# A recommendation tower on one core: twelfth feature looked up by one-hot matmuls, four gathers fewer

### Which function is being tuned?

```python
e = jnp.stack([tbl_0[ids[:, 0]], ..., tbl_25[ids[:, 25]]], axis=1)      # 512 x 26 x 128
all_emb = jnp.concatenate([bottom_output[:, None, :], e], axis=1)       # 512 x 27 x 128
gram = jnp.einsum('bfd,bgd->bfg', all_emb, all_emb)
z = gram[:, _TRIU_I, _TRIU_J]                                           # 351 pairs
h = jnp.concatenate([z, bottom_output], axis=1)
h = jnp.maximum(h @ W_top1 + b_top1, 0.0)                               # 479 -> 512
h = jnp.maximum(h @ W_top2 + b_top2, 0.0)                               # 512 -> 256
y = h @ W_top3                                                          # 256 -> 1
```

### What does the change do?

Feature 25 (1250 rows) moves from the gathered list to the hot list, which then has twelve; 14 features and 56 gathers remain. The batches of transposes follow from `NG`: for each tile 4, 4, 3, 2 and 1 in place of 4, 4, 3, 3 and 1. The sixth pair of hot features, which held one, holds two. The entries of `PACE` are counted anew; those for the fifth pair product and for layer 1's third and fourth counts go.

```diff
-ONEHOT = [1, 2, 3, 5, 7, 16, 18, 19, 20, 22, 24]
+ONEHOT = [1, 2, 3, 5, 7, 16, 18, 19, 20, 22, 24, 25]
...
-ORS = [8] * 10 + [10]
+ORS = [8] * 10 + [10] * 2
...
-PACE = {4 + 3 * n: ("hot", n) for n in range(1, NO + 1)}
-PACE.update({42: ("gram", 1), 43: ("gram", 2), 45: ("gram", 3), 47: ("gram", 4), 49: ("l1", 1), 51: ("l1", 2),
-             53: ("l2", 1), 54: ("gram", 5), 56: ("l1", 3), 58: ("l1", 4)})
+PACE = {4 + 3 * n: ("hot", n) for n in range(1, NO - 1)}
+PACE.update({39: ("hot", NO - 1), 42: ("gram", 1), 43: ("gram", 2), 45: ("gram", 3), 47: ("gram", 4), 50: ("l1", 1),
+             52: ("l1", 2), 54: ("l2", 1)})
```

### What did one profiled run look like?

How to read it: one execution, slowest core, us unless ns; L and a number is a source line. 1 busy time by engine, 2 the same in 40 slices (tenths; PEclk the granted TensorE clock), 3 DMA queues, 4 the chain that set the end, 5 groups by cost and what they waited for, 6 DMA issues and landing times.

```text
span 102.6 us, 2517 instructions
## 1 busy us (share of the span) xinstructions
PE 96.4 (94%) x980; PEld 81.8 (80%) x980; DVE 73.2 (71%) x161; ACT 61.0 (59%) x146; POOL 62.6 (61%) x69
## 2 busy tenths in 40 slices
PE   5999998999999999999999999969999899998982
PEld 2347885888888888888879999969999798997971
DVE  3089999999999999999972899950714904198120
ACT  4075738299986984993236999812752923196220
POOL 5878777777777777777877777777777700000000
PEclk9999999999999999999999999999999999999998
DMA  1899899999798798999122222221212210000000
GB/s 38 152 386 393 164 331 131 364 338 277 170 311 276 204 324 105 389 368 293 47 56 58 58 53 59 54 51 51 58 51 56 53 26 0 10 0 0 6 0 1
DMA packets 6636, 14.78 MB, mean 144 GB/s; under 512 B 1824, under 2 KB 2336, under 8 KB 6624
## 3 DMA queue, kind: packets, MB, share of 16 engines
q1 hardware_dynamic: 4704, 10.68, 35.2%
q0 software_dynamic: 1920, 3.94, 13.4%
HBM read 14.61 MB, written 0.00 MB: 142 GB/s over the span
## 4 chain that ended last, share of the span: by engine, by line
PE 71%; DVE 16%; DMA 4%; ACT 4%; issue 3%; SPq 0%; DVEq 0%
PE gram_ps L561 14%; PE gram_ps L529 11%; PE gram_ps L524 9%; PE mlp_ps L590 8%; PE turn_ps L542 6%; PE mlp_ps L524 6%; PE mlp_ps L529 6%; DVE hot L484 6%; DVE z_sb L268 4%; DMA ids_bc<-in_ids_t_dram 4%; PE mlp_ps L630 4%; DVE lower_sb L489 4%; PE mlp_ps L566 3%; PE mlp_ps L638 2%; ACT z_sb L268 2%
## 5 line engine op out<-in xcount | busy, mean ns | idle before, releaser
L386 POOL DMA_INDIRECT emb<-in_tbl_dram,ids_sb x60 | 61.1, 1018 | 18.7 <-issue 18.0
L484 DVE TENSOR_SCALAR hot<-ids_bc,row_f 125x1024 fp32r<-125x1024 int32 x43 | 30.4, 764 | 0.0
L268 DVE COPY z_sb<-gram_ps 32x128 f32<-32x128 f32 (+1 forms) x64 | 17.0, 266 | 11.3 <-PE gram_ps L561 10.1
L268 ACT COPY z_sb<-gram_ps 32x128 f32<-32x128 f32 (+1 forms) x64 | 15.6, 244 | 7.9 <-PE gram_ps L561 7.1
L561 PE MATMUL gram_ps<-embT 128*64 128x56 f32 x512 | 16.3, 223 | 0.5 <-ACT embT L255 0.2
L561 PEld LDWEIGHTS gram_ps<-embT 128*64 128x64 f32 x512 | 15.5, 138 | 1.5 <-issue 0.8
L524 PE MATMUL gram_ps<-hot,upper_sb 125*128 125x512 f32 x64 | 16.6, 402 | 0.0
L529 PE MATMUL gram_ps<-hot,lower_sb 125*128 125x512 f32 x64 | 16.0, 392 | 0.3 <-DVE lower_sb L489 0.3
L529 PEld LDWEIGHTS gram_ps<-hot,lower_sb 125*128 125x128 f32 x64 | 11.9, 188 | 3.3 <-DVE lower_sb L489 0.8
L413 ACT CAST upper_sb<-tbl_sb 125x512 fp32r<-125x512 f32 (+1 forms) x22 | 13.1, 651 | 1.9 <-DMA tbl_sb<-in_hot_tables_dram 1.2
L489 DVE TENSOR_TENSOR lower_sb<-tbl_sb,upper_sb 125x1024 fp32r<-125x1024 f32 (+2 forms) x13 | 13.7, 1064 | 0.0
(11 more groups left out here) (50 smaller groups left out, 77.1 us busy)
## 6 DMA issues: line engine op xcount, KB each, us to landing
tbl_sb<-in_hot_tables_dram SPq DMA_DIRECT2D x9, 512.0 KB, 6.0
ids_bc<-in_ids_t_dram SPq DMA_DIRECT2D x11, 256.0 KB, 5.0
emb<-in_tbl_dram,ids_sb POOLq DMA_INDIRECT x60, 4.8
w1p_sb<-in_w_pairs_dram SPq DMA_DIRECT2D x1, 768.0 KB, 8.2
tbl_sb<-in_hot_tables_dram SPq DMA_DIRECT2D x1, 640.0 KB, 6.9
tbl_sb<-in_hot_tables_dram SPq DMA_DIRECT2D x2, 256.0 KB, 4.7
w_sb<-in_W_top_dram SPq DMA_DIRECT2D x1, 512.0 KB, 10.6
bot_sb<-in_bottom_t_dram SPq DMA_DIRECT2D x1, 256.0 KB, 7.4
```

Of the source, the lines that this page charges most:

```text
L268: last = copy(dst.rearrange("p w b (k q) -> p w b k q", k=2), own)
L386: pool.indirect_dma_start(emb[:, t % 2, s, :], None, tbls[f], bass.IndirectOffsetOnAxis(ids_sb[:, t, f:f + 1], 0))\
L484: nc.vector.tensor_scalar(hot[0:OP, b, r:r + 2, :], ids_bc[0:OP, a, :, :], rows[0:OP, r:r + 1], None, ALU.is_equal).then_inc(hot_ready, 2)
```

### How long did it take before?

| what | before |
|---|---|
| median of 3 runs (lowest, highest) | 104.51 us (103.84, 104.56) |
| the profiled execution's own time | 104.44 us |
| its span, granted TensorE clock | 102.6 us, 0.996 |
| PE busy | 96.4 us (94%), 980 matmuls |
| DVE busy | 73.2 us (71%) |
| ACT busy | 61.0 us (59%) |
| POOL busy | 62.6 us (61%), 60 gathers |
| share of PE in the chain that ended last | 71% |

### Faster or slower?

The edit cost 4.4% of the run time.

| what | before | after |
|---|---|---|
| median (lowest, highest), 10 runs each | 104.51 us (103.84, 104.87) | 109.02 us (108.59, 109.36) |
| ratio, 95% interval | | 1.044 (1.0414 to 1.0467), slower |
| the profiled execution's own time | 104.44 us | 109.22 us |
| its span, granted TensorE clock | 102.6 us, 0.996 | 107.4 us, 1.0 |
| PE busy | 96.4 us | 100.6 us |

The medians differ by 4.51 us, the two profiled executions by 4.78. The interval of the ratio covers 4.3 to 4.9 us.

A forecast was written before the change was run, and what follows sets the result against it. The prediction took TensorE to bound the kernel where the change acts: 4.57 us of added matmuls - 0.44 of transposes + 0.46 of longer wait = +4.6 us, giving 109.0 us, range 108.2 to 109.7.

The forecast's parts named there:

- A second feature of 1250 rows costs what the first costs, 4.57 us: End of TensorE's hot-feature chain: 20 added matmuls of 512 columns cost 2.30 + 2.27 = 4.57 us.
- Four transposes go, 0.44 us, all on the path: TensorE's chain: four transposes removed at 0.11 us each, saving 0.44 us.
- The wait for ScalarE's copy grows from 0.23 to 0.69 us, by 0.46: Between last hot matmul and first pair product: fewer covering transposes and a longer copy add 0.46 us of waiting.
- the estimate of 0.13 us: ScalarE's copy after the last hot matmul: moving two features instead of one takes 0.13 us more.
- Perhaps 0.1 us comes back where VectorE takes a smaller batch: Where VectorE takes a smaller batch: a possible gain of 0.1 us, not included in the +4.6 us sum.
- VectorE isn't in the way: it ends at 54.7 us, TensorE wants the lower part at 55.7: Twelfth hot feature: VectorE's added 3.50 + 1.48 us ends at 54.7 us, before TensorE needs it at about 55.7.
- The gathers give nothing back: Tail: last gather, started at 80.9 us, lands before the last transpose at 86.61 us, so fewer gathers save nothing.
- Some 5 us sooner: GpSimd's gathers: with four fewer they end some 5 us sooner, and nobody waits for them.

### Why was the prediction right?

**The main cause.** The twelfth looked-up feature adds 20 matmuls of 512 columns to TensorE. The chain of waits that sets the time ran through TensorE there without a gap, so they are paid in full: 4.58 us in the trace, where the medians rose by 4.51 us (104.51 to 109.02). Two runs show it. The kernel before with 20 such matmuls issued a second time, and nothing else added, took 109.04 against 104.45 us. The changed kernel with three quarters of VectorE's work for the new feature taken away (3.6 us less) still took 109.00 us.

**"A second feature of 1250 rows costs what the first costs, 4.57 us."** Right: 2.30 + 2.28 us, at the end of the same chain.

**"Four transposes go, 0.44 us, all on the path."** Right in size: for tiles 0, 2 and 3 a batch on the path takes 0.22 us where 0.33 stood, and tile 1 loses its 0.11 too. But this fourth one was not on the path. It ran beside ScalarE's copy, and TensorE still waited 0.23 us for that copy behind the transposes, so taking it away pays nothing. The forecast charges that back in its next term, as a longer wait, and the sum comes out the same.

**"The wait for ScalarE's copy grows from 0.23 to 0.69 us, by 0.46."** The mechanism was right and the size was off. Of the four transposes behind the last hot feature, which ran beside ScalarE's copy of its result, one is left. With the batch of two that had moved ahead of the last feature put back behind it, the stretch from the last hot matmul to the first pair product stayed at 0.87 us, and the chain from the third hot feature to the first pair product was 0.26 us shorter (108.42 us for the kernel, against 104.28 before). So the copy sets the stretch, and the transposes in it are free. The term that was mis-sized is the estimate of 0.13 us for copying two features instead of one: the first copy went from 384 to 597 ns, 0.21 us more, and the stretch from 0.67 to 0.87 us. The growth of the wait in the chain is then (0.87 - 0.11) - 0.23 = 0.53 us. The sum with measured terms is 4.58 - 0.44 + 0.53 = 4.67 us for a forecast of 4.6. The two profiled executions differ by 4.78 us. Of this, 0.13 lies ahead of the third feature's second half, which started at 17.65 us before and at 17.78 after; over all traces its start lies between 17.20 and 17.78 us, so it moves from one execution to the next.

The estimate of 0.13 us came without a row. It is about what the copies of 1024 columns would give (1.12 us, or 1.1 ns per column, so 0.14 us for 128 columns more); the copies of a part of the tiles in this place cost more, 213 ns for 128 more columns. The Trainium skill, Perfetto Trace Analysis, section "Optimizing Scalar/DVE Operations", says that where ScalarE isn't saturated but leaves another engine idle, breaking up its instructions may let work finish sooner. The kernel does this already: it copies tile 0 ahead of the other three, so TensorE waits for the 0.6 us of the smaller part and not for the 1.94 us of both. A finer split was not tried.

**"Perhaps 0.1 us comes back where VectorE takes a smaller batch."** It didn't. From the first pair product to the last transpose the chain took 33.05 us before and 32.81 after, 0.24 us less, and 0.22 of this are the two transposes that went there.

**"VectorE isn't in the way: it ends at 54.7 us, TensorE wants the lower part at 55.7."** Right in substance: 54.5 and 55.42 us. The forecast's own rows give 55.41 for TensorE and not 55.7 (52.89, two transposes, one block of 2.30 us). With most of VectorE's work for the feature cut the time stayed the same. But it was only 0.9 us ahead, and it is the next limit: with the new feature's 20 matmuls cut to two, TensorE waited 1.35 us for VectorE's lower part, and the first pair product came 2.62 us earlier, where 18 matmuls fewer would have given 4.1 us.

**"The gathers give nothing back."** Right. With four gathers fewer and all transposes left, the kernel before took 104.48 against 104.45 us. "Some 5 us sooner" was too much: in the change the last gather starts 2.3 us earlier, as the recounted waits hold GpSimd for 2.6 us. It still starts 12.8 us ahead of the last transpose. Whether the recounted waits are needed, or what the old ones would do, wasn't tried.

### What carries over to other kernels?

Ask first on which engine the chain runs where the work is moved to: moving work from an engine that nothing waits for (here GpSimd, whose last gather started 5.7 us ahead of the last transpose and had 2.5 to 7.3 us to landing, 4.8 in the median) to the one that the chain runs through cost its whole duration, 4.58 us, and paid nothing back from the gathers. When work behind a stage is taken away or moved ahead of it, look for what it covered: two transposes that had run beside ScalarE's copy were free there and cost their 0.22 us ahead of the last feature. And when an engine's work is cut, the gain ends at the next engine in line, and it can shrink again if TensorE's granted clock falls after the idle time, as it did with the new feature's matmuls cut to two.

### What did the runs show of the hardware?

TensorE's clock can eat a part of a saving. With the last hot feature cut to two matmuls, TensorE was busy for 0.62 us of the 2 us from 54 to 56 us, after 1.26 us of the 2 us before; the granted clock was 0.93 in that stretch, 0.50 in the next (the lower of the two levels, 1.2 GHz), 0.72 in the one after, and full again behind it. The 64 pair products that fell into it took 3.50 us, against 2.08 us at the full clock. Three of four executions showed the lower clock in their mean (0.984) and took 107.74 to 108.22 us, the fourth had 1.0 and took 106.84 us. The change itself, with a single wait of 0.78 us there, kept 1.00. The Trainium skill, TensorE: Matmul & The Clock Gate, section "What's actually happening", says that the throttled state is the default and that activity releases the throttle; by that, the trace agrees, with 0.50 after the idle stretch and 1.00 again once TensorE had been kept busy.

ScalarE's copies out of the accumulators aren't priced by their columns alone: 1024 columns for all four tiles took 1.12 us, 768 columns for three tiles 1.54 us and 256 for one tile 0.60 us. The 768-column copy began while the one ahead of it was ending and ran beside TensorE's pair products; which of these makes it long, no run here tells apart.
